# A graph network kernel: the table stage in block pairs over two engines, and half of the padding transfers on SyncE's queue

**Trace summary.** How to read it: one execution, slowest core, us unless ns; L and a number is a source line. 1 busy time by engine, 2 the same in 40 slices (tenths; PEclk the granted TensorE clock), 3 DMA queues, 4 the chain that set the end, 5 groups by cost and what they waited for, 6 DMA issues and landing times. The chain is left out here.

```text
span 6223.4 us, 161555 instructions
## 1 busy us (share of the span) xinstructions
PE 4736.2 (76%) x32911; PEld 3096.6 (50%) x32912; DVE 4865.2 (78%) x24174; ACT 3916.0 (63%) x10369; POOL 3951.7 (63%) x5736
## 2 busy tenths in 40 slices
PE   1357777777777775688888888888658888885799
PEld 0235444444444443344444544444335555554799
DVE  6558787788878873799999999999877777777233
ACT  3047666666666664688888888888766666665000
POOL 2257777777777777466666666666468888886000
PEclk8579999999989997899999999999879999998899
DMA  8866666666666665655555555555447777774798
GB/s 216 266 203 229 224 216 223 223 224 216 226 225 220 221 225 179 191 155 155 155 155 155 155 154 154 155 155 154 110 135 213 214 219 212 214 213 139 303 362 339
DMA packets 910049, 1259.92 MB, mean 202 GB/s; under 512 B 267924, under 2 KB 774787, under 8 KB 891092
## 3 DMA queue, kind: packets, MB, share of 16 engines
q1 hardware_dynamic: 777704, 841.96, 47.9%
q0 software_dynamic: 92624, 333.99, 14.2%
q10 hardware_dynamic: 39580, 82.35, 3.7%
HBM read 832.11 MB, written 425.87 MB: 202 GB/s over the span
## 5 line engine op out<-in xcount | busy, mean ns | idle before, releaser
L869 POOL DMA_INDIRECT rows<-rowS,idx x1616 | 1618.4, 1001 | 521.2 <-issue 506.1
L1540 DVE CUSTOM_DVE_ANT_1 junk<-bufh,attb 128x128 bf16<-128x128 f32 x7296 | 1721.7, 296 | 14.8 <-ACT bufh L1580 8.3
L1509 POOL TENSOR_SCALAR one<-io128b,bufh 128x128 bf16<-128x128 bf16 x912 | 799.0, 876 | 760.0 <-DMA bufh<-rows 760.0
L940 DVE TENSOR_SCALAR one_c<-ioc,codes,pairS 128x392 bf16<-128x392 f16 x2352 | 906.7, 386 | 296.4 <-DMA pairS<-pairs 204.1
L2271 PE MATMUL psm<-msg,onem 128*128 128x260 f32 x3648 | 912.7, 395 | 227.1 <-issue 197.9
L1108 PE MATMUL psa<-one_c,one_s 128*128 128x392 bf16 x2352 | 564.9, 352 | 475.4 <-ACT cnts L994 444.2
L2271 PEld LDWEIGHTS psm<-msg,onem 128*128 128x128 f32 x3648 | 643.8, 190 | 495.7 <-issue 424.1
L1620 PE MATMUL pre<-P3h,oneT 128*128 x5472 | 757.9, 275 | 0.0
L1576 ACT ACTIVATE lg<-pre 128x512 f32<-128x512 f32 x912 | 544.6, 597 | 318.1 <-PE pre L1620 312.7
L2237 DVE TENSOR_TENSOR msg<-oj,alpha 128x512 f32<-128x512 f32 x608 | 534.0, 878 | 209.9 <-issue 191.6
L2207 ACT ACTIVATE dist_m<-io,nloA 128x128 f32<-128x128 f32 x1216 | 454.9, 398 | 360.0 <-PE psm L2271 335.9
(11 more groups left out here) (298 smaller groups left out, 8397.2 us busy)
## 6 DMA issues: line engine op xcount, KB each, us to landing
bufh<-rows SPq DMA_DIRECT2D x912, 322.0 KB, 3.2
oj<-rows SPq DMA_DIRECT2D x912, 256.0 KB, 3.2
adj<-adj SPq DMA_DIRECT2D x70, 1568.0 KB, 9.2
adj<-cnts ACTq DMA_DIRECT2D x49, 1568.0 KB
eaS<-in_edge_attr_dram SPq DMA_DIRECT2D x201, 256.0 KB
low<-dlow SPq DMA_DIRECT2D x202, 252.0 KB
adj_early<-adj SPq DMA_DIRECT2D x28, 1568.0 KB, 8.1
rows<-blanktail POOLq DMA_DIRECT2D x20, 1610.0 KB, 43.1
```

The costliest lines, as they stand in the source:

```text
L869: eng.indirect_dma_start(out=m["rows"][h], out_offset=bass.IndirectOffsetOnAxis(ap=idx[s][:, k:k + 1], axis=0), in_=rows[s][:, k, :], in_o ...
L940: eng.tensor_scalar(one_c[r][:, k, :], m["ioc"][:, :], m["codes"][:, span(t * GQ + q, 1)], pair[q][:, k, 1:2], ALU.add, ALU.is_equal)
L1509: eng.tensor_scalar(one[j % PRE][:, 1, :], m["io128b"][:, :], buf[j][:, 1, 0, C + D:C + D + 1], 0.0, ALU.add, ALU.is_equal).then_inc(secon ...
L1540: ins = eng.tensor_tensor_reduce(junk[q][:, k * H + h, :, :], buf[j][:, k, :, h * D:(h + 1) * D], attb[:, :, h, :], 1.0, 0.0, ALU.mult, AL ...
```

**Starting point.**

| | us |
|---|---|
| time, median of 3 (6213.01 to 6223.69) | 6218.91 |
| the profiled execution | 6225.09 |
| its span | 6223.4 |
| PE busy | 4736.2 (76%) |
| VectorE (DVE) busy | 4865.2 (78%) |
| ScalarE (ACT) busy | 3916.0 (63%) |
| GpSimd (POOL) busy | 3951.7 (63%) |

**Task.**

```python
def _L0_gnn_ref(x, edge_attr, W, att, bias, bn_gamma, bn_beta, edge_index):
    i, j = (edge_index[0], edge_index[1])
    x_i = x[i]
    x_j = x[j]
    out_i = act(jnp.concatenate([x_i, edge_attr], -1) @ W).reshape(-1, HEADS, DIM)
    out_j = act(jnp.concatenate([x_j, edge_attr], -1) @ W).reshape(-1, HEADS, DIM)
    alpha = act((jnp.concatenate([out_i, out_j], -1) * att).sum(-1))
    ...
    alpha = segment_softmax(alpha, i, N_NODES)
    msg = out_j * alpha[:, :, None]
    aggr = jax.ops.segment_sum(msg, i, num_segments=N_NODES)
    return aggr.mean(1) + bias

def _L1_gnn_ref(x, edge_index, W1, b1, W2, b2):
    ...
    h = gcn_conv(x, src, dst, W1, b1)
    h = gcn_conv(h, src, dst, W2, b2)
    return jax.nn.relu(h)
x = _layernorm(x + _L0_gnn_ref(x, edge_attr_64, ...), axis=-1)
x = _layernorm(x + _L1_gnn_ref(x, edge_index, ...), axis=-1)
```

**Change tried.** The table stage no longer uses the helper for chunks of seven blocks. It takes two blocks at a time: one transpose turns both, ScalarE copies the result out and makes the first two of the three bfloat16 parts, VectorE makes the differences and the third part, and SyncE stores four pairs (eight blocks) at once from three buffers. GpSimd issues only the 50 padding transfers to `rows[0]` there. The 50 to `rows[1]` are issued by SyncE in the spread stage, two after each of the first 25 blocks of four groups; GpSimd waits for all of them before the first scatter to `rows[1]`. The tile `fill` lives through both stages.

```diff
@@ -227,6 +227,7 @@
             m["wsc"] = sb(lists, "wsc", [P, z.NG], fp32)
             m["lastu"] = sb(lists, "lastu", [1, 2, HB], i32)
             m["startS"] = sb(lists, "startS", [1, z.NR], i32)
+            m["fill"] = sb(lists, "fill", [P, UT, RW], fp32)
             key_stage(nc, z, m, sb, ps, sem, x, src, dst)
             table_stage(nc, z, m, sb, ps, sem, W)
             spread_stage(nc, z, m, sb, ps, sem, ea)
@@ -741,6 +742,10 @@
             "pre_ready", "exp_done", "out_ready"))
         deg_ready = sem(ctx, "deg_ready")
         stored = [sem(ctx, f"adj_stored{u}") for u in range(2)]
+        filled = sem(ctx, "filled_second")
+        cut = z.groups[0] // NR_BUF
+        each = -(-HB // cut)
+        fill_rows = [r.rearrange("(u p k) c -> p u (k c)", p=P, k=UT) for r in m["rows"]]
         block = ctx.enter_context(nc.Block())
         full, tail = z.rem // K, z.rem % K
         ea_g = ea[0:(NG - 1) * P * K, :].rearrange("(g p k) d -> g p k d", p=P, k=K)
@@ -847,13 +852,20 @@
                 for s in range(NR_BUF):
                     body(b, s)
 
+            def blocks_and_fills(b):
+                blocks(b)
+                for j in range(each):
+                    fill_last(eng, z, m, fill_rows, m["fill"], 1, each * b + j, filled)
+
             for s in range(2):
                 load_ea(0, s)
                 load_low(0, s)
                 load_window(0, s)
             for q in range(GQ):
                 load_pairs(0, 0, q)
-            rounds(eng, NB, blocks)
+            assert each * cut == HB
+            rounds(eng, cut, blocks_and_fills)
+            rounds(eng, NB, blocks, cut)
             after(eng, body)
 
         @block.gpsimd
@@ -876,7 +888,9 @@
                 for s in range(NR_BUF):
                     scatter(b, s, h)
 
-            by_half(eng, blocks)
+            rounds(eng, cut, lambda b: blocks(b, 0))
+            eng.wait_ge(filled, 16 * HB)
+            rounds(eng, NB, lambda b: blocks(b, 1), cut)
             after(eng, scatter)
             for s in range(NR_BUF):
                 eng.wait_ge(sent[s], (NG + NR_BUF - 1 - s) // NR_BUF * 16 * K)
@@ -1361,85 +1375,143 @@
         over(eng, chunk)
 
 
+def fill_last(eng, z, m, rows, fill, h, b, filled):
+
+    u = eng.value_load(m["lastu"][0:1, h, span(b, 1)], min_val=0, max_val=z.NUH[h] + z.HB - 1)
+    eng.dma_start(rows[h][:, bass.ds(u, 1), :],
+                  fill[:, :, :].rearrange("p (o k) c -> p o (k c)", o=1)).then_inc(filled, 16)
+
+
 def table_stage(nc, z, m, sb, ps, sem, W):
 
-    HB = z.HB
+    NB, HB = z.NB, z.HB
+    NP = -(-NB // 2)
+    PER, NBITS, NT, NW, NR = 4, 3, 2, 3, 3
+    n_chunk = -(-NP // PER)
     with ExitStack() as ctx:
         Wsb = sb(ctx, "Wsb", [P, C], fp32)
-        part = sb(ctx, "part", [P, BC * C], fp32)
-        bits = [sb(ctx, f"bits{j}", [P, BC, PARTS, C], bf16) for j in range(2)]
+        xT = [sb(ctx, f"tab_xT{q}", [P, P], fp32) for q in range(NT)]
+        part = [sb(ctx, f"part{q}", [P, 2, C], fp32) for q in range(NR)]
+        bits = [sb(ctx, f"bits{q}", [P, 2 * PER, PARTS, C], bf16) for q in range(NBITS)]
         blank = sb(ctx, "blank", [P, PARTS * C], bf16)
-        fill = sb(ctx, "fill", [P, UT, RW], fp32)
-        v = sem(ctx, "v_tab")
-        spilled = [sem(ctx, f"spilled{j}") for j in range(2)]
-        half_in = sem(ctx, "half_in")
-        zeroed, filled = sem(ctx, "zeroed"), sem(ctx, "filled_rows")
-        per = 512 // C * C
+        fill = m["fill"]
+        psT = [ps(ctx, f"tab_psT{q}", [P, 512], fp32) for q in range(NT)]
+        psW = [ps(ctx, f"tab_psW{q}", [P, 2, 512], fp32) for q in range(NW)]
+        turned, xT_ready, times, hi, rest1, mid, rest2, lo = (
+            sem(ctx, f"tab_{n}") for n in ("turned", "xT", "times", "hi", "rest1", "mid", "rest2", "lo"))
+        spilled = [sem(ctx, f"spilled{q}") for q in range(NBITS)]
+        w_in, half_in, zeroed, filled, blank_out = (
+            sem(ctx, n) for n in ("tab_w_in", "half_in", "zeroed", "filled_rows", "blank_out"))
+        block = ctx.enter_context(nc.Block())
         table = m["ptab"].rearrange("(b p n) c -> p b (n c)", p=P, n=PARTS)
         rows = [r.rearrange("(u p k) c -> p u (k c)", p=P, k=UT) for r in m["rows"]]
 
-        def finish(eng, i, psW, finished):
-            j = i % 2
-            own = bits[j][:, :, :, :]
-
...
-            widths = [min(per, BC * C - q * per) for q in range(len(psW))]
-            nq = len(psW)
-            wait(eng, spilled[j], i // 2 * 16)
-            for q, w in enumerate(widths):
-                eng.tensor_copy(cols(0, q, w), flat(psW[q][:, 0:w], w)).then_inc(v, 1)
-            eng.wait_ge(v, i * 4 * nq + nq)
-            for q, w in enumerate(widths):
-                eng.tensor_tensor(flat(part[:, q * per:q * per + w], w), flat(psW[q][:, 0:w], w), cols(0, q, w),
-                                  ALU.subtract).then_inc(v, 1)
-            eng.wait_ge(v, i * 4 * nq + 2 * nq)
...
-            for q, w in enumerate(widths):
-                ins = eng.tensor_copy(cols(2, q, w), flat(part[:, q * per:q * per + w], w))
-            ins.then_inc(finished, 1)
-
-        def each(eng, i):
-            eng.dma_start(table[:, i * BC:(i + 1) * BC, :],
-                          bits[i % 2][:, :, :, :].rearrange("p b n c -> p b (n c)")).then_inc(spilled[i % 2], 16)
-            if i == z.NB // BC - 1:
-                for j in range(2):
-                    eng.wait_ge(spilled[j], 16 * ((i + 2 - j) // 2))
-                eng.wait_ge(half_in, 32)
-
-        def w_dma(eng, w_in):
-            eng.dma_start(Wsb[:, :], W).then_inc(w_in, 16)
+        def width(p):
+            return min(2, NB - 2 * p)
+
+        def own(p, n):
+            o = p % PER * 2
+            return bits[p // PER % NBITS][:, o:o + width(p), n, :]
+
+        def left(p):
+            return part[p % NR][:, 0:width(p), :]
+
+        @block.sync
+        def _(eng):
+            for j in range(2):
+                eng.dma_start(Wsb[j * D:(j + 1) * D, :], W[0:D, :]).then_inc(w_in, 16)
             for j in range(2):
                 eng.dma_start(m["W2d"][j * D:(j + 1) * D, :], W[D:2 * D, :]).then_inc(half_in, 16)
-
-        def set_up(block):
-
-            @block.gpsimd
-            def _(eng):
-                eng.memset(blank[:, :], 0.0).then_inc(zeroed, 1)
-                eng.memset(fill[:, :, :], 0.0).then_inc(zeroed, 1)
-                eng.wait_ge(zeroed, 2)
-                eng.memset(fill[:, :, C + D:C + D + 1], 1.0).then_inc(zeroed, 1)
-                eng.wait_ge(zeroed, 3)
-                eng.dma_start(table[:, z.NB, :], blank[:, :]).then_inc(filled, 16)
-                for h in range(2):
-                    for b in range(HB):
-                        u = eng.value_load(m["lastu"][0:1, h, b:b + 1], min_val=0, max_val=z.NUH[h] + HB - 1)
-                        eng.dma_start(rows[h][:, bass.ds(u, 1), :],
-                                      fill[:, :, :].rearrange("p (o k) c -> p o (k c)", o=1)).then_inc(filled, 16)
-                eng.wait_ge(filled, 16 * (1 + 2 * HB))
-
-        chunk_transform(nc, z, ctx, sb, ps, sem, m, "tab", m["xn"], Wsb[0:D, :], w_dma, C, finish, each, set_up)
+            eng.wait_ge(zeroed, 3)
+            eng.dma_start(table[:, NB, :], blank[:, :]).then_inc(blank_out, 16)
+            for c in range(n_chunk):
+                first, end = c * PER * 2, min((c + 1) * PER * 2, NB)
+                eng.wait_ge(lo, min((c + 1) * PER, NP))
+                eng.dma_start(table[:, first:end, :],
+                              bits[c % NBITS][:, 0:end - first, :, :].rearrange("p b n c -> p b (n c)"))\
+                   .then_inc(spilled[c % NBITS], 16)
+            for q in range(NBITS):
+                eng.wait_ge(spilled[q], 16 * ((n_chunk + NBITS - 1 - q) // NBITS))
+            eng.wait_ge(half_in, 32)
+            eng.wait_ge(blank_out, 16)
+
+        @block.gpsimd
+        def _(eng):
+            eng.memset(fill[:, :, :], 0.0).then_inc(zeroed, 1)
+            eng.memset(blank[:, :], 0.0).then_inc(zeroed, 1)
+            eng.wait_ge(zeroed, 2)
+            eng.memset(fill[:, :, C + D:C + D + 1], 1.0).then_inc(zeroed, 1)
+            eng.wait_ge(zeroed, 3)
+            for b in range(HB):
+                fill_last(eng, z, m, rows, fill, 0, b, filled)
+            eng.wait_ge(filled, 16 * HB)
+
+        @block.tensor
+        def _(eng):
+            def turn(p):
+                wait(eng, xT_ready, p - NT + 1)
+                eng.transpose(psT[p % NT][0:width(p) * D, 0:P],
+                              m["xn"][:, 2 * p:2 * p + width(p), :].rearrange("p b d -> p (b d)"), m["ident"][:, :])\
+                   .then_inc(turned, 1)
+
+            eng.wait_ge(w_in, 32)
+            for p in range(NT):
+                turn(p)
+            for p in range(NP):
+                eng.wait_ge(xT_ready, p + 1)
+                wait(eng, rest1, p - NW + 1)
+                for j in range(width(p)):
```

(51 more changed lines are left out.)

**After the run.** The edit saved 1.0% of the run time.

The changed kernel takes 6161.35 us (median of 4, 6152.5 to 6164.79) against 6221.3 us before: a ratio of 0.9898, 95% interval 0.9885 to 0.9912, so about 1.0% or 60 us faster. The profiled execution took 6152.5 us, the fastest of the four; its span is 6150.8 us against 6223.4 us.

The account below looks back on a forecast made before the run. The prediction took GpSimd's padding transfers to end the table stage and GpSimd's scatter to pace the spread stage: 6218.9 - 70 (table stage) + 8 (spread stage) = 6157 us, between 6137 and 6194; faster 0.89.

Parts of the forecast that it names:

- That GpSimd ends the stage before and after: Table stage: it ends with GpSimd's padding transfers, not the arithmetic; after the change 55 us of pairs against 74 us.
- The forecast of 2.2 us a block pair: Table stage, VectorE: two subtracts of 0.68 us and one cast of 0.42 us, some 2.2 us with waits; 25 pairs, 55 us.
- 70 us less in the table stage: Table stage: 50 fewer GpSimd transfers at 1.48 us save 74 us; denser stores stretch the transfers by about 4 us.
- 8 us more in the spread stage: Spread stage: 50 moved transfers on the pairs' queue fit mostly into VectorE's slack; 8 us for the 25 blocks.
- The prediction's rival: Spread stage: each moved transfer holds up pairs 2.8 us; 140 us added, 70 saved, 6289 us; slower given 0.06.
- each transfer lands within 2.8 us: Padding transfers, table stage: each lands within 2.8 us of issue; also used for the moved ones in the spread stage.
- 1.48 us as what a transfer costs GpSimd: Table stage: GpSimd issues 100 transfers from 195.1 to 341.9 us, one each 1.48 us; 50 fewer save 74 us.

**Why the prediction was right.**

**The cause of the gain.** The table stage before ran two chains side by side: the arithmetic, which ended at 308 us, and 100 padding transfers on GpSimd, of which the last was issued at 341.9 us. The change shortened both, to 242.7 and 275.5 us: the spread stage starts at 283.2 us instead of 353.7 us, 70.5 us sooner. The moved transfers give some 13 us of that back in the spread stage, which leaves the measured gain (ratio 0.9898, 60 us by the medians). The two profiled spans differ by 73 us, since the profiled execution after was the fastest of its four and the one before was slower than its median. Neither half does it alone. With the old arithmetic and half of the transfers moved the kernel took 6193.5 us against 6216.8 before (-23 us); with the new arithmetic and all 100 transfers in the stage 6224.2 us (+7 us).

**That GpSimd ends the stage before and after (right).** The arithmetic ends at 242.7 us, GpSimd's last transfer starts at 275.5 us. What the argument left out is the 16 transfer engines: from 206 to 258 us they are full (366 GB/s), and GpSimd issues one transfer each 1.79 us; after that one each 1.4 us. With 14 of the 50 issued by SyncE instead, GpSimd was done 20 us sooner, but the stage ended only 9.4 us sooner, with the engines full to 270 us. The forecast of 2.2 us a block pair was too long (casts of successive pairs start (242.3 - 200.3) / 24 = 1.75 us apart), which changed nothing, as it was 33 us off the path.

**70 us less in the table stage (right in sum, by two errors of 4 us that cancel).** The forecast was 74 us less 4 us for denser traffic. Measured from the first to the last transfer: 146.8 us became 80.6 us, 66.2 us less. The stretch was 8 us, not 4: they stand 1.64 us apart instead of 1.48. The same 50 beside the old arithmetic took 73.1 us, so the denser stores account for 7.5 us. That the sum still came out is luck: another 4 us, which the forecast didn't have, came at the end of the stage: from the start of the last transfer to the next stage's first load 11.8 us before, 7.7 us after. With 100 transfers beside the new arithmetic it was 11.7 us again, so it goes with the number of transfers; why was not settled.

**8 us more in the spread stage (right in kind, low in size, and by a narrow margin).** The 8 us came from no sum, only from the view that two transfers fit mostly into VectorE's slack, so that they lie in the measured range is in part luck. First to last scatter took 2103.4 and 2110.7 us in the two executions with nothing moved, and 2115.0 to 2126.8 us, 2120.1 in the mean, in the six with the 50 moved transfers where the change puts them: 13 us by the means, 4 to 23 us between single executions. The prediction's rival, that each moved transfer holds up the loads of the pairs for 2.8 us and VectorE never catches up, has the kind of delay right: VectorE's waiting for pairs in the first half rose from 103 to 169 us, 1.3 us for each transfer. But VectorE does catch up, since GpSimd paces the stage and VectorE runs ahead of it; only 10.7 to 26.4 us of waiting reached GpSimd, against 2.0 and 2.4 us with nothing moved. That lead is used up at about two transfers in a row: twice as many, four in a row, cost 88 us more, and three times as many, six in a row, 158 us more, 1.8 and 1.6 us for each extra one. The same 150 transfers two at a time after three other groups cost only 18 us over the change. These three groups also lie away from the block's store of the adjacency matrix, after which VectorE already waited 3.7 us and more with nothing moved; row and place were not tried apart.

**What the argument had wrong.** It said that each transfer lands within 2.8 us; that is the median, and the longest took 6.7 us. The 2.8 us were also taken for what a transfer can hold up the loads behind it; SyncE's queue needs 1.6 us for each, its place read and the issue. It read 1.48 us as what a transfer costs GpSimd. That is 0.54 us of issue and 0.83 us or more of reading its place, one read after the other; with the moved transfers issued by GpSimd in the spread stage, each cost 0.57 us and the kernel 27 us over the changed one, not 74 us. In the table stage the sum of both is the right price, so the 74 us held as far as the transfer engines are not full. The figure would have misled for any other place.

**Noise.** The code behind the spread stage, untouched, took 3742 us before and 3737 us after in the profiled executions, and from 3735 to 3749 us over all versions, so the 4 us between forecast (6157) and median (6161) say nothing.

**What to carry to other kernels.**

Where two chains run side by side and one ends 34 us after the other (341.9 against 308 us here), shorten both or neither, and time the halves together: alone these were worth 23 us and nothing. Work moved onto a queue that feeds another engine is cheap as long as one hold-up is shorter than that engine's lead; here small pieces between the loads, away from another large store, cost much less than one row beside it. A transfer whose place is read at run time costs its issuer the read too, unless the issuer is still busy with earlier work. When two chains end close together, look also at what they share: once the transfer engines are full, faster issuing gains little.

**What the runs showed of the hardware.**

- GpSimd's reads of a place for a transfer do not overlap: five in a row took 4.17 us, 0.83 us each, and 5.9 us (1.2 us each) while the transfer engines were full. The Trainium skill, "DMA: Bandwidth & Descriptors", section "Latency and other measured facts", gives a floor of about 600 ns for a tensor load; if the read of a place is one, these runs lie above it, at 1.4 to 2 times the floor.
- The transfers of the table stage reached 366 GB/s over 52 us with the engines' share at 1.02, slices of 2 us up to 391 GB/s, and 369 GB/s over 64 us with 14 of them on SyncE's queue. The Trainium skill, "DMA: Bandwidth & Descriptors", section "Specifications", gives about 358 GB/s for one core's share of the memory, half of a stack's 716 GB/s; this kernel, on one core, lies somewhat above it.
- PE's granted clock was 0.50, 1.2 GHz, through the table stage, before (192 to 346 us) and after (192 to 283 us); the new arithmetic ends early all the same.
- Issuing slows down while the transfer engines are full: GpSimd's transfers stood 1.79 us apart up to 258 us and 1.4 us after it. With 14 transfers added to SyncE's queue in the table stage, a pair of them took 2.1 to 2.6 us to issue at the stage's start and 2.1 us at its end, but 7.4 to 10.5 us from 222 to 264 us. What stood behind waited: the stores came later, and the arithmetic ended at 254.7 us instead of 242.7 us. By what means the issuer is held is not shown.
